# Keys and values rotated by GpSimd in natural order, and the opening's order of loads and instructions, in a gated cross-attention kernel

**Profiler page.** One profiled execution on the slowest core, in us unless ns is written; L12 is line 12 of the kernel. 1 busy time (PEld: TensorE's weight loads), 2 busy tenths in 40 slices (PEclk: granted clock), 3 DMA queues, 4 the chain that ended last, 5 costly groups with the idle time before them and its releaser, 6 DMA issues.

```text
span 183.2 us, 4653 instructions
## 1 busy us (share of the span) xinstructions
PE 168.4 (92%) x1768; PEld 147.8 (81%) x1768; DVE 136.4 (74%) x313; ACT 124.9 (68%) x241; POOL 79.0 (43%) x50
## 2 busy tenths in 40 slices
PE   0889995999999999999999999988999999999993
PEld 0667864898898988988988889877768999999992
DVE  3766876878787788778877878777765487777863
ACT  3358886787888788888888788879798633333410
POOL 0062001766545664566446654675466411111220
PEclk9999999999999999999999999999999999999999
DMA  5995322424433432541542421312210001000003
GB/s 158 342 263 188 86 47 51 116 77 115 109 103 90 122 94 65 124 134 30 147 106 83 115 54 36 101 35 48 52 63 4 0 0 32 29 31 30 2 0 115
DMA packets 10133, 15.56 MB, mean 85 GB/s; under 512 B 1536, under 2 KB 4864, under 8 KB 10112
## 3 DMA queue, kind: packets, MB, share of 16 engines
q1 hardware_dynamic: 10112, 15.28, 30.0%
HBM read 9.96 MB, written 1.05 MB: 60 GB/s over the span
## 4 chain that ended last, share of the span: by engine, by line
PE 72%; DVE 15%; DMA 6%; ACT 3%; issue 2%; SPq 0%; DVEq 0%
PE ps_t L721 20%; PE ps_a L721 20%; PE ps_c L721 15%; PE ps_s L721 9%; DVE mx L560 8%; DMA f1w<-w_f_dram 6%; DVE q_hl L553 5%; PE ps_s L809 3%; PE ps_t L835 2%; PE ps_s L835 2%; PE ps_t L970 1%; DVE y L700 1%; ACT L435 1%; ACT p_f L398 1%; ACT xn L380 1%
## 5 line engine op out<-in xcount | busy, mean ns | idle before, releaser
L321 POOL TENSOR_TENSOR p_lo<-p_f,p_hi 128x1024 f16<-128x1024 f32 x32 | 68.5, 2141 | 51.9 <-ACT p_hi L418 44.7
L560 DVE TENSOR_REDUCE mx<-ps_s 128x2 f32<-128x512 f32 x64 | 44.0, 691 | 15.4 <-PE ps_s L721 14.4
L398 ACT ACTIVATE p_f<-ps_t 128x1024 f32<-128x1024 f32 x32 | 32.7, 1022 | 11.1 <-PE ps_t L721 11.1
L418 ACT ACTIVATE p_hi<-ps_t 128x1024 f16<-128x1024 f32 x32 | 32.8, 1024 | 0.0
L356 ACT ACTIVATE q_hl<-ps_a 64x256 fp32r<-64x256 f32 x64 | 24.2, 379 | 8.6 <-PE ps_a L721 8.3
L553 DVE TENSOR_TENSOR q_hl<-ps_a,q_hl 64x256 fp32r<-64x256 f32 x64 | 27.0, 422 | 3.2 <-ACT q_hl L356 1.7
L721 PEld LDWEIGHTS ps_c<-v_hi,p_hi 128*128 128x128 f16 x256 | 23.7, 98 | 6.2 <-issue 3.7
L721 PE MATMUL ps_c<-v_hi,p_hi 128*128 128x65 f16 x256 | 26.9, 196 | 0.1
L721 PE MATMUL ps_c<-v_lo,p_hi 128*128 128x64 f16 x256 | 26.7, 193 | 0.0
L721 PE MATMUL ps_c<-v_hi,p_lo 128*128 128x65 f16 x256 | 26.7, 193 | 0.0
L721 PE MATMUL ps_s<-k_hi,q_hl 128*128 128x256 f32 x128 | 25.5, 283 | 0.3 <-DVE m_lo L506 0.3
(11 more groups left out here) (121 smaller groups left out, 361.0 us busy)
## 6 DMA issues: line engine op xcount, KB each, us to landing
q_hm<-q_hl SPq DMA_DIRECT2D x32, 128.0 KB, 2.3
wo<-w_o_dram SPq DMA_DIRECT2D x8, 320.0 KB, 2.9
f1w<-w_f_dram SPq DMA_DIRECT2D x8, 288.0 KB, 3.0
wq<-w_q_dram SPq DMA_DIRECT2D x8, 256.0 KB, 2.8
out_dram<-y SPq DMA_DIRECT2D x8, 128.0 KB, 1.8
kvr<-kv_rope_dram SPq DMA_DIRECT2D x1, 640.0 KB, 6.2
x_sb<-x_rows_dram SPq DMA_DIRECT2D x2, 256.0 KB, 3.7
wkr<-w_kr_dram SPq DMA_DIRECT2D x8, 64.0 KB, 2.1
```

The lines of the kernel that those rows point to most:

```text
L321: nc.gpsimd.tensor_tensor(p_lo[:, b].rearrange("p j h s -> p (j h s)"), p_f32[:, b % 2, :], p_hi[:, b].rearrange("p j h s -> p (j h s)"), ...
L398: nc.scalar.activation(p_f32[:, b % 2, :], scores_t, ACT.Exp)
L418: nc.scalar.activation(p_hi[:, b].rearrange("p j h s -> p (j h s)"), scores_t, ACT.Exp).then_inc(phi_set, 1)
L560: nc.vector.tensor_reduce(mx[:, b, 2 * h:2 * h + 2], ps_s[:, h, :].rearrange("p (c l) -> p c l", c=SC), AX_X, ALU.max).then_inc(max_set, 1)
```

**Timings so far.**

| | before |
|---|---|
| time, median of 3 runs | 185.67 us (185.6 to 185.92) |
| the profiled execution: its own time / its span | 185.07 us / 183.2 us |
| TensorE busy | 168.4 us (92% of the span) |
| VectorE busy | 136.4 us (74%) |
| ScalarE busy | 124.9 us (68%) |
| GpSimd busy | 79.0 us (43%) |
| HBM read / written | 9.96 MB / 1.05 MB |

**Computes.**

```python
def _rotate_half(x):
    h = x.shape[-1] // 2
    return jnp.concatenate([-x[..., h:], x[..., :h]], axis=-1)
...
q_hk = (layernorm(x) @ Wq.T).reshape(b, s, H, K)
q_big = jnp.einsum('bshk,hkq->bshq', q_hk, w_kc_q)
kv_rope = kv_c * cos[None] + _rotate_half(kv_c) * sin[None]
q_r = jnp.einsum('bshq,hqr->bhsr', q_big, W_qr)
k_r = jnp.einsum('bld,hdr->bhlr', kv_rope, W_kr)
scores = jnp.einsum('bhsr,bhlr->bhsl', q_r, k_r)
attn = jax.nn.softmax(scores, axis=-1)
ctx_c = jnp.einsum('bhsl,bld->bhsd', attn, kv_rope)
ctx_lat = jnp.einsum('bhsd,hkd->bshk', ctx_c, w_kc_kv)
x = x + tanh(g_xattn) * (ctx_lat.reshape(b, s, H * K) @ Wo.T)
x = x + tanh(g_ffn) * (layernorm(x) @ (weight * scale[:, None]).T + bias)
```

**Change tried.** The context now comes in natural order with tables for each row, and GpSimd makes the whole rotation: a product with the cosines, two crossed products with the sines, and a sum that is written twice, side by side, so that a plain 128 x 128 transpose gives the keys in both halves. The values are read from that sum. GpSimd also normalises the last four row tiles of x. The loads and each engine's opening are put in another order, the keys go through other PSUM banks, and the product of the feed-forward weights moves into GpSimd's second step.

```diff
@@ sync @@
+            load(f1w[:], w_f1[0], f1w_in)
             load(x_sb[:, 0:2, :], x[:, 0:2, :], x_in[0])
-            load(f1w[:], w_f1[0], f1w_in)
+            load(ident_sb[:], identity, ident_in)
+            load(wq[:], w_q[0], wq_in)
             load(x_sb[:, 2:4, :], x[:, 2:4, :], x_in[1])
-            load(wq[:], w_q[0], wq_in)
-            load(idents[:], identities, ident_in)
             load(wkr[:], w_kr[0], wkr_in)
-            load(kvr[:], kv_rope, kvr_in)
+            load(kvp[:], kv_tables, kvp_in)
             load(x_sb[:, 4:, :], x[:, 4:, :], x_in[2])
-            load(gate[:], gates.partition_broadcast(P), gate_in)
-            load(wo[:], w_o[0], wo_in)
...
             reload(wkr[:], w_kr[1], f3_done, 1, wkr_in)
-            load(ffn_raw[:], w_ffn, ffn_in)
-            load(rowo[:], rows_o.partition_broadcast(P), small_in)
+            load(gate[:], gates.partition_broadcast(P), gate_in)
             copy_queries(0, 0)
             reload(f1w[:], w_f1[2], f1_done, 2, f1w_in)
             copy_queries(0, 1)
+            reload(wq[:], w_q[2], f2_done, 2, wq_in)
             put_maxima(0, 0)
-            reload(wq[:], w_q[2], f2_done, 2, wq_in)
             copy_queries(0, 2)
+            load(wo[:], w_o[0], wo_in)
+            load(ffn_raw[:], w_ffn, ffn_in)
+            load(rowo[:], rows_o.partition_broadcast(P), small_in)
@@ gpsimd @@
-            gp.wait_ge(kvr_in, 16)
-            for b in range(B):
-                nc.gpsimd.tensor_tensor(turned[:, b * S:(b + 1) * S], kvr[:, b * S:(b + 1) * S], kvr[:, T:],
-                                        ALU.mult).then_inc(turned_set, 1)
+            def rotate(b, e):
...
+                nc.gpsimd.tensor_tensor(whole, kv, cos, ALU.mult)
+                nc.gpsimd.tensor_tensor(crossed[:, :, :, lo], kv[:, :, :, hi], sin[:, :, :, lo], ALU.mult)
+                nc.gpsimd.tensor_tensor(crossed[:, :, :, hi], kv[:, :, :, lo], sin[:, :, :, hi],
+                                        ALU.mult).then_inc(krm_set, 1)
+
+            def rotated(b, e, nth):
+                gp.wait_ge(krm_set, nth)
+                tiles, shape = slice(SC * b, SC * e), [P, SC * (e - b), 2, DC]
+                nc.gpsimd.tensor_tensor(kr[:, tiles], kr_cos[:, tiles].unsqueeze(2).broadcast_to(shape),
+                                        kr_sin[:, tiles].unsqueeze(2).broadcast_to(shape),
+                                        ALU.add).then_inc(kr_set, e - b)
+
+            def normalise(i):
+                gp.wait_ge(rstd_set, i - 1)
+                for t in LN_GROUPS[i]:
+                    nc.gpsimd.tensor_scalar(xn[:, t, :], x_sb[:, t, :], mv[:, t, 0:1], rstd[:, t:t + 1],
+                                            ALU.subtract, ALU.mult).then_inc(xnp_set, 1)
+
+            gp.wait_ge(kvp_in, 16)
+            rotate(0, 1)
+            rotated(0, 1, 1)
+            rotate(1, 2)
+            rotated(1, 2, 2)
+            rotate(2, 4)
+            rotated(2, 4, 3)
+            normalise(2)
+            normalise(3)
@@ scalar, opening @@
             deviation(0)
             fold_g(0)
+            fold_mt(0)
             deviation(1)
             turned_high(0)
-            fold_mt(0)
+            fold_m(0)
             turned_high(1)
-            fold_m(0)
             keys_high(0)
+            deviation(2)
             queries_high(0, 0)
-            deviation(2)
+            fold_g(1)
             keys_high(1)
-            fold_g(1)
-            nc.scalar.activation(warm[:], eps[:], ACT.Tanh)
-            normalise(4)
-            normalise(5)
             queries_high(0, 1)
-            turned_high(2)
             fold_mt(1)
             maxima_row(0, 0)
-            normalise(6)
-            normalise(7)
+            turned_high(2)
+            deviation(3)
+            fold_m(1)
+            nc.scalar.activation(warm[:], eps[:], ACT.Tanh)
             queries_high(0, 2)
+            keys_high(2)
             turned_high(3)
-            act.wait_ge(gate_in, 16)
-            nc.scalar.activation(tanhs[:], gate[:], ACT.Tanh).then_inc(tanh_set, 1)
-            keys_high(2)
+            keys_high(3)
@@ tensor @@
             def keys(b):
-                pe.wait_ge(turned_set, b + 1)
-                pe.wait_ge(xtlo_set, b + 1)
-                mm(ps_b(b)[:, 0:S], ident4, turned[:, b * S:(b + 1) * S], True, True).then_inc(k_done, 1)
+                pe.wait_ge(kr_set, b + 1)
+                if b >= 2:
+                    pe.wait_ge(klo_set, b)
+                for j in range(SC):
+                    ins = nc.tensor.transpose(ps_k(b)[:, P * j:P * j + P],
+                                              kr[:, SC * b + j].rearrange("p n d -> p (n d)"), ident)
+                ins.then_inc(k_done, 1)
...
             fold_1(0)
+            fold_2(0)
             pe.wait_ge(ident_in, 16)
             turn_rows(0)
-            fold_2(0)
+            fold_3(0)
             turn_rows(1)
-            fold_3(0)
             keys(0)
-            queries(0, 0)
+            queries_1(0)
+            fold_1(1)
             keys(1)
-            fold_1(1)
-            pe.wait_ge(klo_set, 1)
-            scores(0, 0, 0)
-            pe.wait_ge(g_set, 2)
-            scores(0, 0, 1)
-            queries(0, 1)
-            def sum_values(tiles):
-                for t in tiles:
-                    ins = mm(ps_c[:, DC * t:DC * t + DC], turned[:, P * t:P * t + P], ident4[:, 0:DC], True, True)
-                return ins
-            pe.wait_ge(turned_set, B)
-            sum_values(range(0, NT // 2))
+            scores_1(0)
+            queries_1(1)
+            fold_2(1)
             turn_rows(2)
-            pe.wait_ge(max_set, 2)
-            fold_2(1)
             turn_maxima(0, 0)
-            sum_values(range(NT // 2, NT)).then_inc(v_done, 1)
-            pe.wait_ge(klo_set, 2)
-            scores(0, 1, 0)
-            pe.wait_ge(mtsb_set, 2)
-            scores(0, 1, 1)
-            pe.wait_ge(xtlo_set, 3)
-            queries(0, 2)
+            fold_3(1)
+            scores_1(1)
+            keys(2)
+            queries_1(2)
+            pe.wait_ge(mlo_set, 2)
             turn_rows(3)
-            keys(2)
+            keys(3)
...
-                    if not (p == 0 and b == 1):
+                    if not opening:
                         scores_t(p, b)
-                    if opening:
-                        pe.wait_ge(max_set, 4)
-                        fold_3(1)
-                        keys(B - 1)
-                        pe.wait_ge(qlo_set, B - 1)
-                        queries(0, B - 1)
-                        pe.wait_ge(klo_set, 3)
```

More of the change, by code:

```diff
@@ L45, with flamingo_kernel @@
 TINY = 1e-20
-def flamingo_kernel(nc, x, kv_rope, identities, w_f1, w_q, w_kr, w_o,
+def flamingo_kernel(nc, x, kv_tables, identity, w_f1, w_q, w_kr, w_o,
                     w_ffn, rows_o, gates, out):
@@ L62, in flamingo_kernel @@
         x_sb = sb("x_sb", [P, NT, DM])
[L64 to L65 removed]
+        kvp = sb("kvp", [P, NT * DC + 2 * SC * DC])
+        ident_sb = sb("ident_sb", [P, P])
         f1w = sb("f1w", [QC, 2 * 2 * K + 2 * 2 * R])
@@ L83, in flamingo_kernel @@
         xt_lo = sb("xt_lo", [P, IC, T], F32R)
-        turned = sb("turned", [P, T])
+        kr = sb("kr", [P, NT, 2, DC])
+        kr_cos = sb("kr_cos", [P, NT, DC])
+        kr_sin = sb("kr_sin", [P, NT, DC])
         k_hi = sb("k_hi", [P, T], F32R)
@@ L133, in flamingo_kernel, with ps_b, ps_k @@
         ps_f = ps_s[:, 1, :]
-        ident, ident4 = idents[:, 0, :], idents[:, 1, :]
+        ident = ident_sb[:]
+        def ps_b(b):
+            return ps_t[:, b // 2, b % 2, :]
+        def ps_k(b):
+            return (ps_c[:, 0:S] if b else ps_s[:, 0, 0:S])
         def ps_i(g):
@@ L140, in ps_w @@
         def ps_w(p, b):
-            return ps_f if p < 2 else ps_i(4 * (p - 2) + b)
+            if p < 2:
+                return ps_b(3) if p else ps_f
+            return ps_i(4 * (p - 2) + b)
         def ps_n(p):
@@ L171, in flamingo_kernel @@
         y_out = sem("y_out")
-        xt_done, f1_done, f2_done, f3_done, nf_done, k_done, v_done = (sem(n) for n in (
-            "xt_done", "f1_done", "f2_done", "f3_done", "nf_done", "k_done", "v_done"))
+        xt_done, f1_done, f2_done, f3_done, nf_done, k_done = (sem(n) for n in (
+            "xt_done", "f1_done", "f2_done", "f3_done", "nf_done", "k_done"))
         q_done, s_done, st_done, mt_done, pv_done = (sem(n) for n in (
@@ L193, in flamingo_kernel @@
         xt2lo_set, wlo_set = sem("xt2lo_set"), sem("wlo_set")
-        rec_set, var_set, var2_set, eps_set, offset_set = (sem(n) for n in (
-            "rec_set", "var_set", "var2_set", "eps_set", "offset_set"))
+        rec_set, var_set, var2_set, eps_set, xnp_set = (sem(n) for n in (
+            "rec_set", "var_set", "var2_set", "eps_set", "xnp_set"))
         st2_set = sem("st2_set")
-        scaled_set, turned_set, vall_set, x1b_set = (sem(n) for n in (
-            "scaled_set", "turned_set", "vall_set", "x1b_set"))
```

(83 more changed lines are left out.)

53 lines of the change are left out of this document (23 added, 30 removed).

**Predicted.** TensorE, busy 168.4 of 183.2 us, was taken as the bound; 2.5 us of work plus 2.8 us of idle time, less 1.5 us for remaining ScalarE and VectorE chains, gave 3.8 us gained: 181.9 us, 180.0 to 184.2 in 8 of 10.

**Effect.** The kernel now needs 2.1% more time.

The changed kernel takes 191.6 us (median of 4 executions, 189.65 to 193.43) against 185.77 us; the ratio is 1.0206, with a 95% interval of 1.0166 to 1.0246. It is slower by about 2%, some 3.8 us. The profiled execution is one of the slow ones, with a span of 191.6 us at a mean granted clock of 0.96; those behind the ratio took 189.0 to 190.1 us at 0.97 to 0.98, so some 3 us of what its trace shows are not in the ratio.

The account below looks back on a forecast made before the run.

Parts of the forecast that it names:

- TensorE loses 2.5 us of work in a stretch without idle time: TensorE's opening: sixteen value-summing matmuls go (about 0.95 + 0.85 us) and keys get cheaper, some 2.5 us of work.
- The two transposes of a batch's keys: TensorE's opening: keys as two transposes cost 0.3 us per batch instead of 0.59, about 1 us over four batches.
- GpSimd needs 1.4 us for each batch's rotation and 0.7 us for a normalisation, and is through by 17 to 19.5 us: GpSimd's opening: rotations 5.6 us in all, four normalisations 2.8 us, started near 8.7 us, done about when TensorE wants the last rows.
- busy until 19 us: GpSimd's opening: its added rotations and normalisations are through by 17 to 19.5 us.
- The 6.5 us between the second and the third transpose of maxima shrink to 3.7 us: TensorE's opening: the second fold moves ahead of that interval, so 2.8 us of lost time come back.
- The second f1w load comes earlier: Loads in the opening: it landed at 14.01 us behind other loads and was expected 1 to 2 us earlier.
- The strongest way to the other side: GpSimd's instructions take twice the estimate, last rows come at 25 us instead of 21, about 187 us; slower had chance 0.08.

**Why the prediction was wrong.**

The forecast was 181.9 us, a gain of 3.8 us; the measured kernel is 2.06% slower (1.66 to 2.46%), with a median of 191.6 us; the ratio stands for some 3.8 us lost. The main cause of the measured outcome is GpSimd together with the new order. The normalisations that the change puts on GpSimd end at 23.3 us where its work had ended at 17.4, so its all-reduce (the maximum of the values over all partitions) runs at 28.9 us instead of 23.7, and its first subtraction, which the first product with the values needs, starts at 36.3 us instead of 31.3. In four variants of the changed kernel (fillers that held TensorE's clock up, the values' low part left out, the third batch's maxima moved up, and the last two together) TensorE's first product with the values waited for that subtraction and started at 38.6 to 39.1 us, against 35.2 us without a wait before. At the same time the new order hangs the third batch's maxima on the fourth batch's queries. The transpose of these maxima came at 31.7 us instead of 28.6. These two limits are of about one length, so that each hides the other: with the maxima moved up alone the kernel took 189.6 us (ratio 1.020), with a constant in place of the all-reduce alone 189.4 us (1.015), with both 186.0 us (0.996, 0.992 to 1.001), level with the kernel before. The gain of the last pair holds the clock's return too: with the constant alone the executions ran at a granted clock of 0.955 to 0.973, with both at 0.98 to 1.00 (full speed is 1). Four such normalisations added to GpSimd in the kernel before, and nothing else of the change but a later read of the result, made it 1.1% slower (0.7 to 1.5%).

Point by point:

- *TensorE loses 2.5 us of work in a stretch without idle time.* The work did go: the sixteen matmuls that summed the values are not there. But the place did not stay full. TensorE came to the third batch's rows at about the time at which GpSimd had them, 18.2 us, and to the fourth batch's ahead of GpSimd, at 23.3. Each of the 32 steps has one transpose of row maxima; the second one was 2.5 us later than before, 1.96 us of it idle time in front of matmuls that waited for VectorE, GpSimd and VectorE again, and it was 2.2 us later even where filler matmuls held the clock up. The two transposes of a batch's keys, put at 0.3 us, took 0.38 at full clock and up to 0.69 at half. Work taken from an engine brings nothing where its inputs come no sooner.
- *GpSimd needs 1.4 us for each batch's rotation and 0.7 us for a normalisation, and is through by 17 to 19.5 us.* This is the step that failed first. The rotation took 1.8 us for each of the first two batches (9.21 to 11.03 us), 6.5 in all against 5.6 forecast. The normalisation took 1.22 us, not 0.7: a two-operation instruction with two column scalars was priced by a product of two tensors of the same size. And the last two could not start before 20.85 us, because their deviation stands in ScalarE's order behind the copy of the third batch's rows (19.80 and 20.28 us). GpSimd was through at 23.3 us. The Trainium skill, "GPSIMD Engine Reference", section "Elementwise — side-by-side cycle accounting", counts about 2.6 cycles of 1.2 GHz for each element of a tensor_tensor, 0.55 us for 256 as an estimate without the fixed cost; the trace has 0.72 us.
- *What follows on GpSimd.* The forecast ended with the last rows and put nothing for the all-reduce and the subtraction behind them. The cost was in the trace of the kernel before: 6.2 us idle in front of the all-reduce and 7.2 us behind it, with "issue" as the reason, on an engine whose first softmax had been ready since 27.4 us. Whatever delays the instruction in front of such a stretch moves all of it. That is why "busy until 19 us" was the wrong question; when the engine can take its next job on the chain was the right one.
- *The 6.5 us between the second and the third transpose of maxima shrink to 3.7 us.* They became 7.1 us. The fold that had stood between was gone, but the new order put the fourth batch's rows, queries and their split in front of VectorE's maxima of the third. With the third batch's scores and maxima moved ahead of the fourth batch's queries the gap was 3.9 us (23.45 to 27.34 us), about as forecast, and the gain was lost to GpSimd.
- *The second f1w load comes earlier.* Right: the fold that reads it started at 12.84 us without a wait, against 14.05, and it brought nothing, as TensorE had to wait elsewhere.
- *The strongest way to the other side: GpSimd's instructions take twice the estimate, the last rows come at 25 us, the time is about 187 us.* The direction and the engine were right, and it was given a chance of 0.08. The last rows came at 23.3 us with a normalisation at 1.7 times the estimate; the price was larger, as the all-reduce and the new order stood behind it.
- *Not foreseen: TensorE's clock.* In the profiled execution the granted clock was 0.50 from 28 to 36 us, that is 1.2 GHz and not 2.4; before it fell, TensorE had been busy for 3.05 of the 5 us from 20 to 25, with waits for VectorE and GpSimd in between. Executions of the changed kernel spread from 189.0 to 193.4 us at clocks of 0.98 to 0.95. The clock alone does not explain the 2%: with the clock held at 0.99 to 1.00 by fillers the kernel took 189.9 us, of which the fillers themselves have 1.9 us on the chain, so that about 2 us are left without the clock (an estimate). And it went with the waits: with both of them gone, and no filler, ten executions ran at 0.98 to 1.00. How much of the 3.8 us is half clock is open. The Trainium skill, "TensorE: Matmul & The Clock Gate", section "What's actually happening", has the same two levels and says that activity releases the throttle; the fillers agree.
- *Not foreseen: VectorE behind GpSimd.* In the profiled execution the low part of the values and the product of the gate and the values' scale took VectorE 2.4 and 2.1 us instead of 0.7 and 0.6, as the values are now read from SBUF and the two instructions ran into GpSimd's subtractions. Leaving the low part out gave 189.2 us (ratio 1.016 against 1.021, overlapping intervals). With GpSimd at rest the same two instructions took 0.74 and 0.15 us; so they did with the clock held up by fillers, where VectorE came to them at 34.5 us, ahead of GpSimd's subtraction.

What is not settled: how much of the loss up to the second transpose of maxima (2.5 us) comes from the rotation on GpSimd and how much from the order of the deviations; no run undid the rotation alone. The kernel without both limits is level and not the forecast 2% faster; in its trace the second transpose of maxima is 2.9 us late (24.95 against 22.09 us), and what would have won that back was not tested. No run either kept the all-reduce and took the normalisations off GpSimd together with the other order of the maxima.

**What to carry to other kernels.**

Before work goes to an engine that looks idle, find its next instruction that others wait for, and read the idle time in front of it: "issue" there was no reserve in this kernel but a stretch that moved as a whole. Price an instruction by a row of the same form, not of the same size. Where an experiment that closes a gap brings nothing, look for the wait that opened behind it and take both away before the theory is dropped.

**What the runs showed of the hardware.**

- Around an all-reduce on GpSimd lie 5.6 us or more in front and 6.8 to 7.8 us behind in which it runs nothing, in every trace that has one: 5.60 and 7.07 us in the changed kernel, 6.21 and 7.24 in the one before, 6.27 and 7.01 with more work in front. The time in front counts from the end of the instruction ahead, and passes while the input is waited for: with the normalisations on VectorE, GpSimd was free for 10.27 us and the all-reduce began 0.14 us behind its input. With a memset instead there was none: it ran 0.05 us behind its input, and the subtraction right behind the softmax. The Trainium skill, "GPSIMD Engine Reference", section "Instruction dispatch", puts a first call to freshly loaded code at approximately 6 us with no visible instruction; the stretch in front agrees. That the one behind is of the same kind is likely and was not tested.
- A VectorE product of one column from two SBUF tensors took 0.15 us with GpSimd at rest, 0.62 us in the kernel before and 2.09 us in the changed one, where it and GpSimd's second subtraction both end at 41.0 us: its recorded duration holds the wait for GpSimd's instruction.
- In the changed kernel matmuls of 256 columns followed each other every 0.21 us from 11.8 to 17 us, at 1.2 GHz, where the kernel before had 0.12 us from 12.3 us on; the granted clock reads 1.00 in that stretch in both. The spacing of equal matmuls is the safer reading early in an execution.
